# Embedding rows of a CIN recommendation tower: joined tables, four fields on the partitions, and shifted copies written through a DRAM scratch

## What was changed

The host lays the 39 tables end to end, and a row's index is its id plus its table's start, added on GpSimd. One gather fetches one row for each of 128 partitions, four fields x 32 examples, so a group takes 10 gathers (the last of 96 rows) instead of a tile's 39. Five DMAs write a group's rows from `emb` to a DRAM scratch `rows`, where a field is a row of 512 numbers, three times over with 8 rows more; in 64-byte pieces. The shifted places are then read from the scratch by 3 + 3 DMAs. The copies that repeated the block, the transposes of `turn_emb` and the ScalarE copies to `x0T` are gone. At the start, the products of group 1 are made by GpSimd and their first layer has places of its own; the loads that feed place 0 of group 0 are issued by ScalarE; the tower's raw weights get buffers of their own. Cut to its core:

```diff
-SHIFT_DMAS = PER_CHUNK + CHUNKS
+SHIFT_DMAS = PER_CHUNK + 3
...
+BY_VECTOR = CHUNKS
+
+LANES = 4
+TAKES = -(-FIELDS // LANES)
+GROUP_B = GROUP_COLS // DIM
+LAST_LANES = (FIELDS - (TAKES - 1) * LANES) * GROUP_B
+STORED_ROWS = FIELDS * PER_CHUNK + 2 * LANES
+STORES = PER_CHUNK + 2
+AHEAD = 3
+TAKES_IN_PHASE = ((0, 1, 2), (3, 4, 5), (6, 7), (8, 9))
 
 PRODUCTS_IN_PHASE = ((0, 1), (2, 3), (4, 5), (6,))
+FIRST_LAYER_AT_FIRST = {1: {4: 0, 7: 1}, 2: {0: 2, 2: 3, 4: 4, 6: 5, 8: 6}}
...
-TURN_EMB_AT = ((6, 7), (7, 1), (7, 4), (7, 8))
-COPY_X0T_AT = ((6, 9), (7, 1), (7, 6), (7, 9))
-REPEAT_AT = 6
-GATHER_FROM = 9
-GATHERS = 3
...
-        idx = sb("idx", [128, FIELDS], I32)
-        emb = sb("emb", [128, TURNED_ROWS * DIM])
-        x0T = sb("x0T", [128, TILE_COLS])
+        all_ids = sb("all_ids", [128, TILES * GROUPS, TAKES], I32)
+        base = sb("base", [128, TAKES], I32)
+        idx = sb("idx", [128, GROUPS, TAKES], I32)
+        emb = sb("emb", [128, 2, TAKES, DIM])
+        rows = nc.dram_tensor("rows", (GROUPS, STORED_ROWS, GROUP_COLS), F32).ap()
...
+
+        def base_dma(eng, g, i):
+            start = -CHUNKS * i % FIELDS
+            eng.dma_start(shifted[i * FIELDS:(i + 1) * FIELDS, g % 2, 0, :], rows[g, start:start + FIELDS, :]
+                          ).then_inc(shifted_in[g % 2], 16)
...
+            def store_group(t, g):
+
+                n = t * GROUPS + g
+                sp.wait_ge(*rows_gathered(t, g))
+                p = g % 2
+                whole = (TAKES - 1) * LANES
+                part = rows[g, 0:PER_CHUNK * FIELDS, :].rearrange("(c f) n -> c f n", c=PER_CHUNK)
+                for c in range(PER_CHUNK):
+                    sp.dma_start(part[c, 0:whole, :].rearrange("(i q) (b d) -> (q b) i d", q=LANES, d=DIM),
+                                 emb[:, p, 0:TAKES - 1, :]).then_inc(stored, 16)
+                sp.dma_start(part[:, whole:FIELDS, :].rearrange("c q (b d) -> (q b) c d", d=DIM),
+                             emb[0:LAST_LANES, p, TAKES - 1:TAKES, :].to_broadcast([LAST_LANES, PER_CHUNK, DIM])
+                             ).then_inc(stored, 16)
+                sp.dma_start(rows[g, PER_CHUNK * FIELDS:STORED_ROWS, :]
+                             .rearrange("(i q) (b d) -> (q b) i d", q=LANES, d=DIM),
+                             emb[:, p, 0:2, :]).then_inc(stored, 16)
+
             def shift_group(t, g):
                 n = t * GROUPS + g
                 p = g % 2
-                if g == 0:
-                    if isinstance(t, int) and t == 0:
-                        sp.wait_ge(w0_summed, 1)
-                    sp.wait_ge(x0T_copied, (t + 1) * 4)
+                if isinstance(n, int) and n == 0:
+                    sp.wait_ge(w0_summed, 1)
                 if not (isinstance(n, int) and n < 2):
                     sp.wait_ge(pairs_used, (n - 1) * CHUNKS)
                     sp.wait_ge(x0r_turned, n - 1)
-                cols = slice(g * GROUP_COLS, (g + 1) * GROUP_COLS)
-                for i in range(PER_CHUNK):
-                    start = -CHUNKS * i % FIELDS
-                    sp.dma_start(shifted[i * FIELDS:(i + 1) * FIELDS, p, 0, :], x0T[start:start + FIELDS, cols]
-                                 ).then_inc(shifted_in[p], 16)
-                for o, k in enumerate(ORDER):
-                    sp.dma_start(shifted[0:chunk_rows(k), p, o + 1, :], x0T[k:k + chunk_rows(k), cols]
+                sp.wait_ge(stored, (n + 1) * STORES * 16)
+                if not (isinstance(n, int) and n == 0):
+                    for i in range(PER_CHUNK):
+                        base_dma(sp, g, i)
+                for a, b in ((0, 2), (2, 4), (4, CHUNKS)):
+                    sp.dma_start(shifted[0:PAIR_ROWS, p, 1 + a:1 + b, :],
+                                 bass.AP(tensor=rows.tensor, offset=rows[g, a:a + 1, :].offset,
+                                         ap=[[GROUP_COLS, PAIR_ROWS], [GROUP_COLS, b - a], [1, GROUP_COLS]])
                                  ).then_inc(shifted_in[p], 16)
...
+            def make_idx(t, g):
+
+                n = t * GROUPS + g
+                pool.tensor_tensor(idx[:, g, :], all_ids[:, bass.ds(n, 1), :].rearrange("p n i -> p (n i)"),
+                                   base[:], ALU.add).then_inc(idx_made, 1)
+
+            def idx_free(t, g):
+
+                n = t * GROUPS + g
+                if not (isinstance(n, int) and n < GROUPS):
+                    pool.wait_ge(*rows_gathered(t - 1, g))
+
+            def emb_free(t, g):
+
+                n = t * GROUPS + g
+                pool.wait_ge(idx_made, n + 1)
+                if not (isinstance(n, int) and n < 2):
+                    pool.wait_ge(stored, (n - 1) * STORES * 16)
+
+            def gather(g, takes):
+                for i in takes:
+                    lanes = 128 if i < TAKES - 1 else LAST_LANES
                     pool.indirect_dma_start(
-                        emb[:, f * DIM:(f + 1) * DIM], None, tables[f],
-                        bass.IndirectOffsetOnAxis(ap=idx[:, f:f + 1], axis=0)).then_inc(gathered, 16)
+                        emb[0:lanes, g % 2, i, :], None, tables,
+                        bass.IndirectOffsetOnAxis(ap=idx[0:lanes, g, i:i + 1], axis=0)).then_inc(gathered[g % 2], 16)
...
-            gather(0, range(FIELDS - 4, FIELDS))
-            pool.wait_ge(emb_turned, 4)
-            load_idx(1)
-            idx_loaded(1)
-            gather(1, range(HEAD))
+            pool.wait_ge(base_in, 16)
+            pool.wait_ge(idx_in, 16)
+            for g in range(GROUPS):
+                make_idx(0, g)
+            for g in range(2):
+                emb_free(0, g)
+                gather(g, range(TAKES))
+            make_products(0, 1, range(CHUNKS))
...
                 for i in range(SLOTS):
-                    behind, phase = divmod(i + 6, GROUPS)
-                    if behind < GROUPS or left:
-                        make_products(t + behind // GROUPS, behind % GROUPS, PRODUCTS_IN_PHASE[phase])
-                    if i < REPEAT_AT and left:
-                        gather(t + 1, range(HEAD + GATHERS * i, HEAD + GATHERS * (i + 1)))
-                    if i == REPEAT_AT and left:
-                        rows_gathered(t + 1)
-                    if i == GATHER_FROM and left > 1:
-                        idx_loaded(t + 2)
-                        pool.wait_ge(emb_turned, (t + 2) * 4)
+                    g, phase = divmod(i, SLOTS_G)
+                    ahead, ahead_phase = divmod(i + 6, SLOTS_G)
+                    coming = g + AHEAD < GROUPS or left
+                    tc, gc = t + (g + AHEAD) // GROUPS, (g + AHEAD) % GROUPS
+                    start = first and i < SLOTS_G
+                    later = g + AHEAD + 1 < GROUPS or left
+                    tl, gl = t + (g + AHEAD + 1) // GROUPS, (g + AHEAD + 1) % GROUPS
+                    if not start and (ahead < GROUPS or left):
+                        make_products(t + ahead // GROUPS, ahead % GROUPS, PRODUCTS_IN_PHASE[ahead_phase])
+                    if start and phase % 2 == 0:
+                        emb_free(0, 2 + phase // 2)
+                    elif coming and phase == 0:
+                        emb_free(tc, gc)
+                    if phase == 2 and later:
+                        idx_free(tl, gl)
                     make_spread(t, i)
-                    if i == REPEAT_AT and left:
-                        for c in range(len(copies)):
-                            repeat(c)
-                        if left > 1:
-                            load_idx(t + 2)
-                    if i >= GATHER_FROM and left > 1:
-                        gather(t + 2, range(GATHERS * (i - GATHER_FROM), GATHERS * (i - GATHER_FROM + 1)))
+                    if start:
+                        gather(2 + phase // 2, range(5 * (phase % 2), 5 * (phase % 2) + 5))
+                    elif coming:
+                        gather(gc, TAKES_IN_PHASE[phase])
+                    if phase == 2 and later:
+                        make_idx(tl, gl)
+                    if start and phase > 1:
+                        make_products(0, 2, PRODUCTS_IN_PHASE[ahead_phase])
...
-            act.wait_ge(gathered, FIELDS * 16)
-            for c in (1, 2):
-                nc.scalar.activation(*copies[c], ACT.Copy).then_inc(emb_copied, 1)
-            for r in (0, 2):
-                act.wait_ge(emb_turned, r + 1)
-                nc.scalar.activation(*copy_x0T_round(r, ring[r]), ACT.Copy).then_inc(x0T_copied, 1)
+            act.wait_ge(w0_summed, 1)
+            act.wait_ge(stored, STORES * 16)
+            for i in range(PER_CHUNK):
+                base_dma(act, 0, i)
...
-            dve.wait_ge(gathered, FIELDS * 16)
-            nc.vector.tensor_copy(*copies[0]).then_inc(emb_copied, 1)
-            for r in (1, 3):
-                dve.wait_ge(emb_turned, r + 1)
-                nc.vector.tensor_copy(*copy_x0T_round(r, ring[r])).then_inc(x0T_copied, 1)
             make_products(0, range(CHUNKS))
...
```

(107 more changed lines are left out.)

8 lines of the change are left out of this document (1 added, 7 removed).

## The program it belongs to

```python
e = jnp.stack([tbl_0[ids[:, 0]], ..., tbl_38[ids[:, 38]]], axis=1)
x0 = xk = e
for W in [f0, f1, f2]:                     # (39*39, 128), (128*39, 128), (128*39, 128)
    z = jnp.einsum('bfd,bgd->bfgd', x0, xk).reshape(b, f * g, d)
    xk = jnp.einsum('bpd,pm->bmd', z, W)
    outs.append(xk)
z = jnp.sum(jnp.concatenate(outs, axis=1), axis=-1)
h = jnp.concatenate([z, dense_ctx], axis=1)
h = jnp.maximum(h @ W_top1 + b_top1, 0.0)
h = jnp.maximum(h @ W_top2 + b_top2, 0.0)
y = h @ W_top3
```

## Baseline

| | |
|---|---|
| time, median of 3 (lowest, highest) | 1394.91 us (1394.33, 1395.91) |
| the profiled execution: its own time, its span | 1394.11 us, 1392.2 us |
| TensorE (PE) busy | 1300.3 us, 93% |
| ScalarE (ACT) busy | 1044.5 us, 75% |
| VectorE (DVE) busy | 1024.2 us, 74% |
| GpSimd (POOL) busy | 688.1 us, 49% |
| mean granted TensorE clock | 0.995 of full speed |
| DMA over the span | 70.20 MB, mean 50 GB/s |

### Profiler output for the unedited kernel

The page is one execution under the profiler, slowest core; times in us unless marked ns, Lnnn a source line. Parts: engine busy times, 40 slices in busy tenths (PEclk is TensorE's granted clock), DMA queues, the critical chain, the costliest instruction groups (busy, mean ns, idle before and its releaser), DMA issues. The chain is left out here.

```text
span 1392.2 us, 20101 instructions
## 1 busy us (share of the span) xinstructions
PE 1300.3 (93%) x5680; PEld 992.0 (71%) x5680; DVE 1024.2 (74%) x766; ACT 1044.5 (75%) x3698; POOL 688.1 (49%) x699
## 2 busy tenths in 40 slices
PE   0479999999999999999999999999999999999988
PEld 0447777777778777777778777777778777777777
DVE  1038788687886688777886778777886778778991
ACT  1038888788886888788887888778887888878861
POOL 7578376533872367632873367632863333321200
PEclk9989999999999999999999999999999999999999
DMA  3072032101221031111221031111222021110100
GB/s 105 15 229 57 19 93 57 50 8 55 57 57 54 1 109 56 26 32 54 57 57 54 1 97 46 31 50 54 57 56 56 1 71 43 47 54 1 53 0 1
DMA packets 46477, 70.20 MB, mean 50 GB/s; under 512 B 10138, under 2 KB 17024, under 8 KB 46144
## 3 DMA queue, kind: packets, MB, share of 16 engines
q1 hardware_dynamic: 36160, 66.63, 15.3%
q0 software_dynamic: 10240, 2.74, 2.1%
HBM read 10.54 MB, written 0.00 MB: 8 GB/s over the span
## 5 line engine op out<-in xcount | busy, mean ns | idle before, releaser
L444 ACT ACTIVATE scaled<-ring,x0r 128x128 f32<-128x128 f32 x3456 | 967.7, 429 | 230.2 <-PE ring L747 211.8
L597 DVE TENSOR_REDUCE x<-scaled 128x64 f32<-128x2560 f32 x256 | 718.9, 2808 | 0.1
L743 PE MATMUL ring<-W1h,x1h 128*128 128x512 f32 (+1 forms) x1280 | 616.1, 481 | 13.8 <-DVE scaled L580 12.9
L744 PE MATMUL ring<-W1l,x1h 128*128 128x512 f32 (+1 forms) x1280 | 495.1, 387 | 0.0
L747 PE MATMUL ring<-W1h,x1l 128*128 128x512 f32 (+1 forms) x1280 | 494.7, 386 | 0.0
L580 DVE TENSOR_TENSOR scaled<-ring,x0r 128x512 f32<-128x512 f32 x384 | 262.6, 688 | 266.3 <-PE ring L747 260.9
L312 POOL DMA_INDIRECT emb<-in_tbl,idx x312 | 304.4, 975 | 85.1 <-issue 78.8
L324 POOL TENSOR_TENSOR shifted<-shifted 117x512 f32<-117x512 f32 (+1 forms) x213 | 271.6, 1296 | 120.0 <-DMA shifted<-x0T 119.1
L743 PEld LDWEIGHTS ring<-W1h,x1h 128*128 128x128 f32 x1280 | 241.4, 189 | 109.3 <-issue 45.8
L744 PEld LDWEIGHTS ring<-W1l,x1h 128*128 128x128 f32 x1280 | 241.9, 189 | 82.5 <-issue 48.8
L340 POOL TENSOR_TENSOR spread<-x0r,mask 128x320 f32<-128x320 f32 x128 | 95.1, 743 | 399.9 <-PE gram_ps L756 309.1
(11 more groups left out here) (75 smaller groups left out, 328.5 us busy)
## 6 DMA issues: line engine op xcount, KB each, us to landing
shifted<-x0T SPq DMA_DIRECT2D x192, 234.0 KB
shifted<-x0T SPq DMA_DIRECT2D x96, 78.0 KB
W<-in_w SPq DMA_DIRECT2D x2, 2496.0 KB
emb<-in_tbl,idx POOLq DMA_INDIRECT x312
shifted<-x0T SPq DMA_DIRECT2D x32, 156.0 KB
emb<-in_wt SPq DMA_DIRECT2D x1, 768.0 KB, 4.7
x0T<-in_wt SPq DMA_DIRECT2D x1, 512.0 KB, 6.5
shifted<-in_w0a SPq DMA_DIRECT2D x1, 409.5 KB
```

The costliest lines, as they stand in the source:

```text
L444: last = nc.scalar.activation(scaled[:, i % 2, pair, :, j2], ring[u % RING][:, (f - a) * CROSS:(f - a + 1) * CROSS], ACT.Copy, scale=x0r[: ...
L597: nc.vector.tensor_reduce(x2[:, i % X2_RING, cols], scaled[:, i % 2, :, cols, :].rearrange("p q m j -> p m q j"), AX.XY, ALU.add).then_inc ...
L743: nc.tensor.matmul(dst, x1h[:, g % 2, c], W1h[:, w], start=True, stop=False)
L744: nc.tensor.matmul(dst, x1h[:, g % 2, c], W1l[:, w], start=False, stop=False)
```

## On the chip

The edit saved 4.3% of the run time.

The kernel after takes 1335.54 us (median of 4, 1334.0 to 1337.28) against 1395.41 us for the kernel before on the same chip (median of 4): ratio 0.9571, 95% interval 0.9555 to 0.9588, 59.9 us less. Its profiled execution took 1334.64 us with a span of 1332.8 us. TensorE is busy 96% of the span, ScalarE and VectorE 76% each, GpSimd 52%; 80.90 MB are moved, 8.20 MB of them written to HBM.

What follows compares the result with a forecast made beforehand. The prediction took TensorE's own work to bound the kernel. From 1394.9 us it took 35 us for the loop and 11 us for the start, giving about 1349 us, 8 in 10 between 1326 and 1374.

Steps and rivals of the forecast that it cites:

- The loop's term: Slot loop: transposes of tiles 1 to 7 and TensorE's waits for ScalarE go, together 38 us, counted as 35.
- the start's term: Start: group 0 ready near 50 us instead of 77.79, less stalls for groups 1 and 2, leaving 11 us.
- TensorE sets the pace in the loop, so work taken off it comes off the end: Slot loop: TensorE busy 9 tenths or more, ScalarE and VectorE near 75%, so TensorE's own work sets the time.
- 28.7 us of transposes and 9.8 us of waits for ScalarE give 38 us, counted as 35: Tiles 1 to 7: 112 matmuls and the waits between their four rounds go; some may turn into other waits.
- The removed ScalarE copies are off the path: Slot loop: removing ScalarE's copies was taken to bring no time of its own.
- Nothing was added in the loop: Slot loop: the sum only took work off; write and read were to run in the shadow of the units.
- Group 0 is in near 50 us instead of 77.79: Start: 10 gathers free group 0 near 20 us, then write with issue some 20 us and read 10.
- The upper bound of 94 ns: DRAM write: price of a 64-byte piece from the other queue's mean packet; the write then takes up to 24 us.
- lower bound of 12 ns: DRAM write: price of a piece from a gathered row's queue time; the write then takes as little as 3 us.
- The late groups 1 and 2 eat 14 to 19 us: Start: stalls for groups 1 and 2 eat half to two thirds of the 28 us, leaving 11.
- The way to slower, 200 ns a piece: DRAM write: 4,000 pieces hold 16 queues 50 us, 32 groups at 55 us end near 1800 us; chance of slower 0.06.

## Looking back

### Why the prediction was right in direction and range, and where its sum was off

It said 1349 us, 35 us from the loop and 11 from the start. Measured were 1335.5 us, with about 27 us from the loop and 33 from the start: the first group was ready 45.2 us earlier, and the next two lost 12.5 of that. The loop's term was 8 us too large and the start's 22 us too small, so the sum was 14 us off; that it was no more is in part luck.

**The main cause of the measured outcome is the shorter train of gathers before the first rows can move on**: 10 of 1.25 us instead of 39. With 29 gathers put ahead again and all else left, the kernel took 1374.55 us, 39.0 us more, of the 59.9 us that the change had won. The other cause is the loop: with the transposes and their copies left out of the kernel before, it took 1373.37 us instead of 1396.13, and 4.69 us a tile less where TensorE didn't stop.

1. *TensorE sets the pace in the loop, so work taken off it comes off the end.* Right. The second and third step of a tile became 0.90 and 3.33 us shorter, the two in which the transposes had lain.

2. *28.7 us of transposes and 9.8 us of waits for ScalarE give 38 us, counted as 35.* The size of what was removed was right: without them, the kernel before was 4.69 us a tile shorter, 33 us over 7 tiles (in the profiled execution two stops of TensorE hid 13 us of it). The split was wrong: transposes put back alone into the kernel after, 25.2 us busy, made the loop only 16.2 us longer. The other 16.6 us came, by this difference, with ScalarE's copies and TensorE's waits for them, where 9.8 us had been counted. "The removed ScalarE copies are off the path" isn't borne out, though no run left out the copies alone; that the sum still fitted is the luck of counting the transposes at full busy time.

3. *Nothing was added in the loop.* The sum had no term for this, and something was added. Every group became about 0.2 us longer, also those that had held no transposes (36.44 to 36.64 us, 40.96 to 41.17 us), some 6 us over 32 groups. Where it lies is shown: second-layer matmuls of 512 columns in an unbroken row start 233.3 ns apart in the kernel after and 228.8 ns in the kernel before. The reason is open. It isn't a denser TensorE: with the transposes put back the untouched groups still took 36.64 us, and without them the kernel before kept 36.4. It isn't the scratch's written pieces: with 3,920 of 4,000 left out it was 36.64. Nor is it the traffic of the reads, since the spacing is 233.3 ns with no DMA packet in flight as well. What remains, untried, is what differs all the time, such as the other places of the tiles in SBUF: `x1h`, which these matmuls read, stands behind other buffers in the kernel after.

4. *Group 0 is in near 50 us instead of 77.79, since the write takes some 20 us and the read 10.* This is the step that failed: it was in at 33.95 us, 16 us sooner, and most of the 22 us by which the start's term was too small is that. From the first store's issue to the first read's issue the write took 5.25 us with its issue, where 20 had been counted, and the read 8.7 us, where 10 had. The upper bound of 94 ns for a 64-byte piece was taken from a mean packet of another size (66.63 MB over 36,160 packets, 1.8 KB). From the run with hardly any stores, 109,760 pieces are worth 22.1% of 16 x 1332.8 us less 16.6% of 16 x 1335.7 us, 1165 us of queue time: an estimate of 10.6 ns a piece, next to the lower bound of 12 ns that a gathered row had given. By that bound and the issue seen here the write was a 5 us matter. The Trainium skill, "DMA: Bandwidth & Descriptors", section "Specifications", names 512 bytes as the smallest transfer for full rate. The traces agree that small pieces are dearer for their bytes: 64 bytes in 10.6 ns are 6 GB/s for one engine, where the kernel before moved 66.63 MB in 15.3% of 16 x 1392 us, 19.5 GB/s. But at 256 KB a group this is 2.7 us of 16 engines in a group of 40.

5. *The late groups 1 and 2 eat 14 to 19 us.* The mechanism was right and the size nearly: 12.5 us. 5.95 us were idle for group 1's rows. Behind them TensorE ran at half clock for 4.9 us, worth 2.5 us, and 3.9 us were idle for group 2's product. The window of the kernel after behind the first stall, with the granted clock as third figure from the end:

```profile
53.30:58.20 4.90, 4.86 (x13) 3.48 (x14) 0.69 (x1) 1.02 (x4) 4.83 (x4) 0.50 0.72 306
```

With group 2's gathers ahead of group 1's products, and the transposes that wait for group 1 later, the kernel took 1325.07 us, 10.5 us less: the loss is the order of GpSimd's and TensorE's work, not the speed of the scratch. A part of group 1's lateness is chance: one of its gathers took 5.64 us instead of 0.95, and with that one moved ahead of group 0's rows the wait was 2.64 us. The clock belongs to the idle time before it: in the run without the stall it stood at 1.00 from 44 to 60 us. The Trainium skill, "TensorE: Matmul & The Clock Gate", Part 1, says that the array's clock is halved after idling and comes back under load. The trace agrees: 0.50 from 53.3 us, 0.99 over the next 12 us.

6. *The way to slower, 200 ns a piece.* It didn't come: the estimate from the runs is 10.6 ns, and the DMA queues, at 22.1% plus 2.3% over the span, were not the limit in the loop: from 285 to 1250 us TensorE waited for no DMA.

### What to carry to other kernels

What comes before the first tile is paid in full, so count how many issues stand before the first piece of data that can move on, and make that batch small. Here the way out to DRAM and back won twice: it let the first rows leave after 10 issues instead of 39, 39.1 us earlier, and from the last gather to the rows' arrival it took 16.3 us, where the way by copies, transposes and SBUF took 21.0. Price small DMA pieces from a row with pieces of the same size, not from a queue's mean packet. When the first batch is early, look for the second: what an in-order engine does between two batches of issues delays the second, and costs idle time and then the half clock. In a loop paced by TensorE, a short helper there with a copy on another engine in its chain can cost its hand-overs too; here they came out, by difference, as dear as the transposes.

### What the runs showed of the hardware that was not expected

- One gather took 5.6 to 6.1 us instead of 0.95, in each kernel at about 20 us of the span, whatever group it belonged to (20.24 before, 20.20 after, 20.09 with 29 gathers ahead, 21.01 at the latest). It didn't move with the work around it, and its cause is open.
- A stop of TensorE of 4.8 us that ends with no releaser in the profile, and half clock behind it, costs 6.7 us; it came at the beginning of two of the looped tiles in one kernel (the one before, without its transposes) whose neighbours have none. Both times a series of 9 packets on the queue that loads instructions began some 0.4 us into it; whether that is the cause was not tested.
- Matmuls of 512 columns in an unbroken row started 228.8 ns apart in the two kernels without the scratch and 233.3 ns in the five with it, whether DMAs ran or not.
- A group's length in the looped tiles repeats to some 0.02 us from tile to tile and from kernel to kernel (36.63 to 36.65 us for the shortest group in all five kernels with the scratch), so a difference of 0.2 us, far below what timing a whole run resolves, can be read from the starts of one instruction.
